# Three PSUM banks each for gate and up, and an activation quantisation in two halves around the fourth chunk's relu and square

**Profiler page.** One profiled execution on the slowest core, in us unless ns is written; L12 is line 12 of the kernel. 1 busy time (PEld: TensorE's weight loads), 2 busy tenths in 40 slices (PEclk: granted clock), 3 DMA queues, 4 the chain that ended last, 5 costly groups with the idle time before them and its releaser, 6 DMA issues.

```text
span 625.3 us, 9834 instructions
## 1 busy us (share of the span) xinstructions
PE 583.8 (93%) x2618; PEld 325.7 (52%) x2618; DVE 474.0 (76%) x879; ACT 456.0 (73%) x788; POOL 375.7 (60%) x344
## 2 busy tenths in 40 slices
PE   6699999999999999979999999999779999999996
PEld 5334454536353643457777777775234444444443
DVE  3628778787777875555787879987799988888874
ACT  1273767767767666348889888988888888888892
POOL 1042626272634445546777777875788788878862
PEclk9999999999999997999999999999999999999999
DMA  8794346646465637035665665653163543643421
GB/s 298 235 265 93 79 109 194 134 168 134 168 135 168 159 131 173 26 97 176 157 194 172 178 182 154 197 157 117 44 102 76 116 112 75 127 101 75 109 59 69
DMA packets 84797, 86.23 MB, mean 138 GB/s; under 512 B 42720, under 2 KB 58592, under 8 KB 84768
## 3 DMA queue, kind: packets, MB, share of 16 engines
q1 hardware_dynamic: 84768, 85.89, 50.9%
HBM read 51.71 MB, written 4.28 MB: 90 GB/s over the span
## 4 chain that ended last, share of the span: by engine, by line
PE 28%; DVE 14%; issue 7%; ACT 5%; POOL 1%; DVEq 1%; DMA 0%; POOLq 0%
PE ps L843 23%; DVE toep L1489 3%; DVE mb L1493 3%; PE ps L1271 2%; DVE st L1416 2%; ACT kv L1334 1%; ACT kv L1336 1%; DVE x_all L1411 1%; PE ps L1316 1%; ACT big L1353 1%; PE ps L1257 1%; POOL big L1620 1%; DVE bm L1509 0%; DVE cf L1442 0%; ACT asq L1344 0%
## 5 line engine op out<-in xcount | busy, mean ns | idle before, releaser
L843 PE MATMUL ps<-kv,toep 128*128 128x288 f32 x640 | 158.6, 410 | 3.9 <-DVE big L888 2.6
L843 PEld LDWEIGHTS ps<-kv,toep 128*128 128x128 f32 x640 | 121.6, 191 | 40.3 <-issue 6.2
L1271 PE MATMUL ps<-wt,xqt 128*128 128x512 bf16 x512 | 118.4, 379 | 13.4 <-DVE toep L1489 13.4
L771 POOL TENSOR_TENSOR pts<-big 128x512 f32<-128x512 f32 x64 | 84.9, 1334 | 52.8 <-ACT big L484 52.7
L484 ACT ACTIVATE big<-ps,kscale 128x512 f32<-128x512 f32 x128 | 85.3, 687 | 37.1 <-PE ps L286 34.4
L1620 POOL TENSOR_TENSOR big<-toep,wst 128x512 f32<-128x512 f32 x64 | 83.1, 1299 | 19.4 <-DVE toep L1489 19.1
L1271 PEld LDWEIGHTS ps<-wt,xqt 128*128 128x128 bf16 x512 | 48.0, 98 | 76.0 <-DVE toep L1489 17.2
L286 PE MATMUL ps<-qx,kx 128*128 128x512 f32 x128 | 75.3, 613 | 7.0 <-DMA qx<-kv 5.2
L831 POOL TENSOR_TENSOR kv<-ctx 128x768 f32<-128x768 f32 (+1 forms) x32 | 52.8, 1649 | 30.6 <-PE ps L843 24.1
L896 DVE TENSOR_REDUCE qo<-big 128x2048 f32 (+1 forms) x30 | 67.8, 2259 | 0.0
L647 DVE RECIPROCAL yt<-ps 128x256 f32<-128x256 f32 (+1 forms) x24 | 54.8, 2285 | 16.4 <-PE ps L308 16.4
(11 more groups left out here) (136 smaller groups left out, 961.2 us busy)
## 6 DMA issues: line engine op xcount, KB each, us to landing
qx<-kv SPq DMA_DIRECT2D x128, 128.0 KB, 2.4
wst<-in_wall SPq DMA_DIRECT2D x12, 1024.0 KB, 6.7
wst<-in_wall SPq DMA_DIRECT2D x48, 256.0 KB, 3.6
toep<-krows SPq DMA_DIRECT2D x32, 256.0 KB, 3.5
ctx<-in_ctxt SPq DMA_DIRECT2D x32, 192.0 KB, 2.6
qo<-in_xt SPq DMA_DIRECT2D x8, 512.0 KB, 4.0
out_y<-ot SPq DMA_DIRECT2D x16, 256.0 KB, 2.9
conv_part<-qo SPq DMA_DIRECT2D x14, 256.0 KB, 2.8
```

The source lines that it names most:

```text
L771: nc.gpsimd.tensor_tensor(pts[:, n % 6, :], pt[:, 0, kv, gp * C:(gp + 1) * C], pt[:, 1, kv, gp * C:(gp + 1) * C], ALU.add).then_inc(s_ps.s ...
L843: mm = pe.matmul(m.ps[:, LB * r + lb, :].rearrange("p (b s) -> p b s", s=WIDE)[:, :, 0:PAIRS], m.toep[r][:, d * P:(d + 1) * P], m.kv[r][:, ...
L1271: mm = pe.matmul(bank[:, n % 2, :], xqt[r][:, k, :], wt[:, k, n * C:(n + 1) * C], start=(k == 0), stop=(k == CK - 1))
```

**Starting point.**

- time, median of 3 runs: 627.32 us (626.79 to 628.92)
- profiled execution: its own time, its span: 627.1 us, 625.3 us
- busy over the span: TensorE, VectorE, ScalarE, GpSimd: 93%, 76%, 73%, 60%
- granted TensorE clock, 505.7 to 575.5 us: 1.00 of full

**Task.**

```python
gate = bit_linear(x, w_gate)                 # 512 -> 2048
up = bit_linear(x, w_up)                     # 512 -> 2048
activated = up * jnp.square(jax.nn.relu(gate))
activated = subln(activated, subln_weight)   # root mean square norm over 2048, times a gain
return bit_linear(activated, w_down)         # 2048 -> 512
```

**Modification.** Gate and up rotate over three banks each (before: two), so that TensorE waits for the chunk three back instead of two; the banks of the last turns are assigned anew. `quantise` becomes two instructions of 1024 columns, one ahead of the fourth chunk's relu and square, one behind them (in turn 1 both stand behind), and `integers` waits for both. Turns 6 to 13 are written out on all compute engines, as the rotation of three banks does not fit a loop over two turns.

```diff
-        turn(5, 1, pair=2)
-        if fori is None:
-            for t in range(6, NT - 2):
-                turn(t, t % 2, pair=t // 2)
-        else:
-            with fori(3, NT // 2 - 1) as i:
-                for r in range(2):
-                    turn(2 * i + r, r, pair=i)
+        for t in range(5, NT - 2):
+            turn(t, t % 2, pair=t // 2)
...
+    def gate_bank(t, n):
+        return m.ps[:, (0, 1, 5)[(t * IC + n) % 3], :]
+
+    def up_bank(t, n):
+        return m.ps[:, (2, 3, 6)[(t * IC + n) % 3], :]
...
             for n in range(IC):
-                if n >= 2:
-                    wait(pe, s_a, t, n - 1)
-                elif after:
-                    wait(pe, s_a, t - 1, n + 3)
-                for bank, wt, s in ((GB, gate_w, s_g), (UB, up_w, s_u)):
+                if after or n == 3:
+                    wait(pe, s_a, t, n - 2)
+                for bank, wt, s in ((gate_bank(t, n), gate_w, s_g), (up_bank(t, n), up_w, s_u)):
...
-        def quantise(t, r):
-            wait(act, s_qs, t, 1)
-            act.activation(act_w[r], act_w[r], ACT.Identity, bias=m.magic[:, 0:1], scale=qs[:]).then_inc(s_a32.sem, 1)
+        def quantise(t, r, part):
+            if part == 0:
+                wait(act, s_qs, t, 1)
+            half = act_w[r][:, part * HF:(part + 1) * HF]
+            act.activation(half, half, ACT.Identity, bias=m.magic[:, 0:1], scale=qs[:]).then_inc(s_a32.sem, 1)
...
             elif after:
-                quantise(t - 1, 1 - r)
+                quantise(t - 1, 1 - r, 0)
             relu(t, 3)
             if after and not last:
-                quantise(t - 1, 1 - r)
+                quantise(t - 1, 1 - r, 0)
+            if after:
+                quantise(t - 1, 1 - r, 1)
             square(t, 2, r)
...
         def integers(t, r, read):
-            wait(pool, s_a32, t, 1)
+            wait(pool, s_a32, t, 2)
```

More of the change, by code:

```diff
@@ L1097, in ffn @@
     ot = two("ot", [P, C])
-    GB, UB, TB, DB = m.ps[:, 0:2, :], m.ps[:, 2:4, :], m.ps[:, 4, :], m.ps[:, 7, :]
+    TB, DB = m.ps[:, 4, :], m.ps[:, 7, :]
     HEAD_TURNED = (20, 25)
@@ L1111, in ffn @@
         "sm", "r4", "mb", "cr", "bm", "rb", "qs", "fd"))
-    s_a32, s_a8, s_dn, s_fin = (sig(n) for n in ("a32", "a8", "dn", "fin"))
+    s_a8, s_dn, s_fin = (sig(n) for n in ("a8", "dn", "fin"))
+    s_a32 = sig("a32", 2)
     d_a8t, d_xqt = ([sig(f"d_{n}{r}") for r in range(2)] for n in ("a8t", "xqt"))
@@ L1120, in ffn, with schedule @@
     outv = out.rearrange("b (t p) c -> (b t) p c", p=P)
-    def schedule(turn, fori=None):
+    def schedule(turn):
         turn(0, 0, after=False, last=False, more=False)
@@ L1133, in schedule @@
         turn(4, 0, pair=2, finals=1)
-        turn(5, 1, pair=2)
-        if fori is None:
-            for t in range(6, NT - 2):
-                turn(t, t % 2, pair=t // 2)
-        else:
-            with fori(3, NT // 2 - 1) as i:
-                for r in range(2):
-                    turn(2 * i + r, r, pair=i)
+        for t in range(5, NT - 2):
+            turn(t, t % 2, pair=t // 2)
         turn(NT - 2, 0, pair=NT // 2 - 1, rows=False)
         turn(NT - 1, 1, pair=NT // 2 - 1, rows=False, more=False)
-    turned_a, turned_b = m.ps[:, 4, :].bitcast(BF16), m.ps[:, 6, :].bitcast(BF16)
+    turned_a, turned_b = m.ps[:, 5, :].bitcast(BF16), m.ps[:, 6, :].bitcast(BF16)
     turned_14 = [turned_a, turned_b]
-    turned_15 = [m.ps[:, b, :].bitcast(BF16)[:, 0:C] for b in (4, 3, 2, 6)]
-    bank_13, last_bank = m.ps[:, 5, :], m.ps[:, 0, :]
+    turned_15 = [m.ps[:, b, :].bitcast(BF16)[:, 0:C] for b in (1, 3, 2, 6)]
+    bank_13, last_bank = m.ps[:, 4, :], m.ps[:, 0, :]
     HF = FF // 2
+    def gate_bank(t, n):
+        return m.ps[:, (0, 1, 5)[(t * IC + n) % 3], :]
+    def up_bank(t, n):
+        return m.ps[:, (2, 3, 6)[(t * IC + n) % 3], :]
     def gain_at(n):
@@ L1264, in turn @@
             for n in range(IC):
-                if n >= 2:
-                    wait(pe, s_a, t, n - 1)
-                elif after:
-                    wait(pe, s_a, t - 1, n + 3)
-                for bank, wt, s in ((GB, gate_w, s_g), (UB, up_w, s_u)):
+                if after or n == 3:
+                    wait(pe, s_a, t, n - 2)
+                for bank, wt, s in ((gate_bank(t, n), gate_w, s_g), (up_bank(t, n), up_w, s_u)):
                     for k in range(CK):
-                        mm = pe.matmul(bank[:, n % 2, :], xqt[r][:, k, :], wt[:, k, n * C:(n + 1) * C],
+                        mm = pe.matmul(bank, xqt[r][:, k, :], wt[:, k, n * C:(n + 1) * C],
                                        start=(k == 0), stop=(k == CK - 1))
@@ L1294, in tensor @@
         pe.wait_ge(m.s_tern.sem, PIECES * 2 // 3)
-        schedule(turn, pe.Fori)
+        schedule(turn)
         for part in range(2):
@@ L1333, in relu @@
             wait(act, s_g, t, n + 1)
-            act.activation(rl[n % 2][:], GB[:, n % 2, :], ACT.Relu).then_inc(s_rl.sem, 1)
+            act.activation(rl[n % 2][:], gate_bank(t, n), ACT.Relu).then_inc(s_rl.sem, 1)
             wait(act, s_rl, t, n + 1)
@@ L1388, in scalar @@
         empty(H2 - 1, 1)
-        schedule(turn, act.Fori)
+        schedule(turn)
         square(NT - 1, 3, 1)
@@ L1488, in chunk @@
                 wait(dve, s_w, tp, np_)
-            nc.vector.tensor_tensor(a[n % 2][:], UB[:, n % 2, :], r2[n % 2][:], ALU.mult).then_inc(s_a.sem, 1)
+            nc.vector.tensor_tensor(a[n % 2][:], up_bank(t, n), r2[n % 2][:], ALU.mult).then_inc(s_a.sem, 1)
         def greatest(t, n, r):
@@ L1588, in vector @@
         multiply(dve, H2 - 1, 1)
-        schedule(turn, dve.Fori)
+        schedule(turn)
         final(NT - 4, 0, NT // 2 - 2)
@@ L1694, in integers_of @@
                                     ).then_inc(done.sem, 1)
-        wait(pool, s_a32, NT - 2, 1)
+        wait(pool, s_a32, NT - 2, 2)
         pool.wait_ge(d_a8t[0].sem, (NT // 2 - 1) * 16)
```

**Forecast.** A ring through ScalarE and VectorE bounds the feed-forward. Three written-out rounds +1.8, turn 5 to 6 0, seven loop rounds +1.1, turn 1 +0.1, last turns about even: about +3 us, to 630.3 us, range 625.8 to 632.8.

**Outcome.** The kernel now needs 1.2% more time.

The changed kernel took 637.24 us (median of 4, 633.10 to 638.35), the kernel before in the same comparison 628.12 us: a ratio of 1.0123, 95% interval 1.0097 to 1.0149. It is slower by about 7.7 us (0.0123 x 628.1); 630.3 us was forecast, in a range that ends at 632.8 us. The medians themselves lie 9.1 us apart (a quotient of 1.0145), which the interval also holds. The profiled execution took 638.35 us with a span of 636.6 us, at the slow end of the four, so the trace shows more than the typical loss.

What follows compares the result with a forecast made beforehand.

Steps and rivals of the forecast that it cites:

- the last turns: End of the feed-forward: the last turn's relu, 1.0 us earlier, about repays the same delay in the two turns before.
- The ring: Feed-forward: ScalarE's quantise and relus, VectorE's reductions and next scale set each round; 11.16 or 11.65 us becomes about 11.77 us.
- ScalarE's fixed cost: On ScalarE: halving the quantise adds one more fixed cost of about 0.1 us, estimated from 2048 and 512 columns.
- the 0.1 us allowed for signalling: Between GpSimd's late fourth weigh and VectorE's greatest: about 0.1 us of signalling goes onto the ring, besides 0.52 us.
- The third bank as mere slack: Gate and up banks: TensorE is not in the ring, so a third bank gives it slack that shortens no round.
- Writing out the loop: Turns 6 to 13: register and branch costs go, but rounds settle at 11.77 instead of 11.6 to 11.65 us.
- The rounds around turn 6: Round from turn 5 to 6, already 11.76 us, grows by 0; the seven loop rounds after it by about 1.1 us.

**Why the prediction had the direction and missed the size.**

The main cause is the halved quantise, in which ScalarE scales a turn's activations in two instructions instead of one. The whole change took 637.24 us, 1.2% more than the kernel before by the ratio. With the quantise put back in one piece, and the three banks and the written-out turns kept, it took 624.88 us; with the halved quantise alone added to the kernel before, 635.29 us against 628.33. Most of the loss goes through GpSimd's order: the whole change with GpSimd's rounding to integers moved behind the fourth chunk's weigh took 627.97 us.

The prediction had this mechanism. The step that failed most is the last turns, which it let cost nothing and which cost 2.4 us in the profiled execution; it also let TensorE's idle time cost nothing, and its clock fell behind two stretches of it.

*The ring, held.* The prediction said that rounds, from one quantise to the next, are set by a ring through ScalarE and VectorE, that GpSimd's integers, coming later, would push the fourth weigh and with it VectorE's greatest, and that rounds would become 11.77 us. They became 11.83 us, with the greatest waiting for that weigh. With integers moved behind the weigh, rounds fell to 11.44 us. So of the 0.67 us that a written-out round grew, 0.39 us is GpSimd's order and the rest, 0.28 us, ScalarE.

*ScalarE's fixed cost, mis-sized.* The prediction put the second instruction at about 0.1 us, from one operation of 2048 columns and a different one of 512. It costs 0.28 us: from the quantise to the start of the third chunk's sum of squares went 472.78 - 469.63 = 3.15 us before and 573.62 - 570.19 = 3.43 us after. So the integers began 1.43 us later after the quantise (3.71 us instead of 2.28), not 1.24 us. The round still came within 0.06 us of the forecast, which is partly luck: the weigh began 1.86 us after the integers, not 1.94 us as before, and the 0.1 us allowed for signalling was not needed in full. Moving integers away uncovers the fixed cost as a cost of its own. The Trainium skill (ScalarE: Activation LUTs, What ACT_TABLE_LOAD costs) gives an activation 186 ns, plus about 93 ns for each per-partition operand, plus 0.833 ns a column, and lets neighbours overlap by about 93 ns; the quantise has two such operands, which makes an estimate of 279 ns for one more. The trace agrees: 0.28 us, and 1232 ns for 1024 columns where that sum gives 1225.

*The third bank as mere slack, held where the quantise is whole.* TensorE is not in the ring there: 624.88 us with three banks, 624.24 us with two.

*Writing out the loop, held.* That it would fall to the round of the other written-out turns as long as the ring allows is what the runs show: 11.15 us with the quantise in one piece, and 3.9 us of gain (0.0062 x 628.3) where the loop alone was written out. With the halved quantise the loop took 12.05 us a round and the written-out turns 11.83 us, so most of that gain was gone. The parts do not add up: 7 us lost and 3.9 us gained, each alone, would make about 3 us, and the whole change lost 7.7 us.

*The rounds around turn 6, the step that failed first.* The prediction gave the round from turn 5 to 6 nothing and the seven after it 1.1 us. In the profiled execution they grew by 0.63 and 2.08 us. The excess is mostly in two rounds of 12.39 and 12.16 us, in which relus waited 0.71 and 1.24 us for TensorE: it had idled 2.36 us for data that a DMA brought, and ran at half its clock behind that. The halved quantise alone showed 1.71 us of idle time at that place and a clock of 1.00. No run has the halved quantise in written-out turns with two banks, so what the third bank adds to that idle time stays open.

*The last turns, the step that failed most.* The prediction let the earlier relu of the last turn repay the delay of the two turns before it. The earlier relu did give 0.86 us (1.0 forecast), but the two rounds grew by 1.72 us: without the row statistics TensorE had fed them at 9.94 and 10.13 us, and now the ring, with the greatest waiting 0.9 us for the weigh, held both at 10.9 us. The halved quantise alone, at a clock of 1.00, has the same: 1.72 us lost and 0.84 us given back. After the last weigh the whole change lost another 1.52 us, where TensorE ran at half its clock from 624 to 626 us; at 1.00 the halved quantise alone took 16.27 us there, as the kernel before did (16.26 us). Together +2.4 us instead of 0, of which 0.9 us is the ring.

The sum of these terms in the feed-forward is +7.13 us where +3 was forecast. TensorE's slow stretches account for about 2 to 2.4 us of it. That is an estimate: 1.5 us behind the last weigh, and 0.5 to 0.9 us in the two rounds around turn 6, which took 24.55 us together, against 24.08 us in the halved quantise alone and 23.66 us at 11.83 us each. About 5 us would remain, at the upper end of the predicted range. No run isolates the share of the clock. The halved quantise alone lost 6.31 us there at a clock of 1.00 (184.07 against 177.76 us), but it keeps the loop, whose longer rounds the whole change does not have. The four executions of the whole change fit that the clock matters: 633.10 us at a mean clock of 0.992, and 636.19 to 638.35 us at 0.979 to 0.981.

What stays open is the 4.17 us ahead of the feed-forward in the profiled execution, in untouched stages; the profile of the halved quantise alone has 3.79 us there too, that of the written-out loop alone -0.13. Both long ones were granted less of TensorE's clock from 30 to 40 us, 0.66 and 0.83, where the others had 1.00; why it fell there no run shows.

**What to carry to other kernels.**

Splitting an instruction so that something else can slip between its halves delays whoever needs both: here that reader stood ahead, in its own engine's fixed order, of work that the ring needed, so find the second half's reader and what queues behind it before pricing the first half's gain. Price the added instruction from the same operation with the same kinds of operands, not from another one. When one change carries several parts, time the parts: here the written-out loop gained 0.6% alone, and the halved quantise hid it.

**What the runs showed of the hardware.**

In the changed kernel TensorE was granted 0.50 of its clock, its level of 1.2 GHz instead of 2.4, from 504 to 506 us and from 624 to 626 us. Ahead of the first stretch it had idled 2.36 us, ahead of the second 1.91 and 1.51 us with 0.61 us of work between. With integers moved behind the weigh, 3.62 us of idle time were followed by 0.50 from 474 to 476 us. Single idle stretches of 1.51 us (kernel before), of 1.71 us (halved quantise alone) and of 2.08 us (changed kernel, up to 457.55 us) were followed by 1.00, so the length of one gap alone did not decide it. The Trainium skill (TensorE: Matmul & The Clock Gate, What's actually happening) says that the gate follows how busy the array has lately been; these traces agree in that each of the falls in the feed-forward came behind idle time, with eight matmuls at 3.24 us instead of 1.89 us behind the gap of 2.36 us. So slack on TensorE, which costs nothing by itself, came back here as a slower TensorE just behind it.
